# Second-order products on the tensor engine: one 128-row matmul per step of the embedding axis, or two 64-row matmuls

### What is the reference?

```python
e = jnp.stack([tbl_f[ids[:, f]] for f in range(26)], axis=1)            # 2048 x 26 x 32
def _cin_layer(x_prev, x0, W, b):
    return jnp.einsum('bik,bjk,hij->bhk', x_prev, x0, W) + b[None, :, None]
x1 = _cin_layer(e, e, W1, b1)                                            # 128 x 26 x 26 weights
x2 = _cin_layer(x1, e, W2, b2)                                           # 128 x 128 x 26 weights
z = jnp.sum(jnp.concatenate([x1, x2], axis=1), axis=-1)
h = jnp.concatenate([z, dense_ctx], axis=1)
h = jnp.maximum(h @ W_top1 + b_top1, 0.0)
h = jnp.maximum(h @ W_top2 + b_top2, 0.0)
y = h @ W_top3
```

### What does the change do?

Each 128-row matmul of `triples` becomes two matmuls of 64 rows: rows 0 to 63 (samples 0 and 1 of the four) and rows 64 to 127 (samples 2 and 3). Each streams 54 columns of a block diagonal that has two blocks in place of four, and writes its own PSUM bank of `ps_t[n]`. `bd` has half the columns, and `triples_out` reads `ps_t` in the new order with the same number of elements. The second layer's weights no longer borrow the memory of `bd[1]` and have their own.

```diff
+SIDE = QUADS // 2
+SAMPLE_W = 512 // SIDE
-        bd = [sb(f"bd{p}", [P, DIM, QUADS, COLS]) for p in range(2)]
+        bd = [sb(f"bd{p}", [P, DIM, SIDE, COLS]) for p in range(2)]
+        w2t = sb("w2t", [P, FIELDS, P])
...
-        ps_t = [pb(f"ps_t{n}", [P, 1024]) for n in range(2)]
+        ps_t_mem = [pb(f"ps_t{n}", [P, 1024]) for n in range(2)]
+        ps_t = [m[:, :].rearrange("p (q c) -> p q c", c=SAMPLE_W) for m in ps_t_mem]
...
                 return nc.scalar.activation(bd[p][:, :, :, :].rearrange("p r q s -> p r (q s)"),
-                                            ident[:, 0:QUADS * COLS].unsqueeze(1).broadcast_to([P, DIM, QUADS * COLS]),
+                                            ident[:, 0:SIDE * COLS].unsqueeze(1).broadcast_to([P, DIM, SIDE * COLS]),
...
-                last = copy(bd[p][rows, :, q, :], et[p][rows, :, :])
+                last = copy(bd[p][rows, :, q % SIDE, :], et[p][rows, :, :])
...
-                        ps_t[n][row:row + rows, :].rearrange("p (r w) -> p r w", w=RW)[:, :, 0:QUADS * COLS].rearrange(
-                            "p r (q s) -> p s q r", q=QUADS)[:, c0:c0 + count, :, :])
+                        ps_t[n][row:row + rows, :, 0:GR * COLS].rearrange("p q (r s) -> p s q r", s=COLS)[
+                            :, c0:c0 + count, :, :])
...
-                    last = nc.tensor.matmul(
-                        ps_t[n][0:ROWS[n], j * RW:j * RW + QUADS * COLS],
-                        prod[h][:, r - h * HR, BASE[n]:BASE[n] + ROWS[n]],
-                        bd[p][:, r, :, :].rearrange("p q s -> p (q s)"), start=True, stop=True)
+                    for u in range(QUADS // SIDE):
+                        rows = slice(u * SIDE * DIM, (u + 1) * SIDE * DIM)
+                        last = nc.tensor.matmul(
+                            ps_t[n][0:ROWS[n], u * SIDE:(u + 1) * SIDE, j * COLS:(j + 1) * COLS],
+                            prod[h][rows, r - h * HR, BASE[n]:BASE[n] + ROWS[n]],
+                            bd[p][rows, r, :, :], start=True, stop=True)
```

More of the change, by code:

```diff
@@ L79 @@
 GPH = GROUPS // 2
-RW = 512 // 4
+SIDE = QUADS // 2
+SAMPLE_W = 512 // SIDE
 GX = [P, 2 + 2 * HALF, HALF]
@@ L176, in build @@
         cb_own_blocks = cb_own[:, :, :, :].rearrange("p n (i s) c -> p s (n i) c", s=OWN_SLOTS)
-        w2t = bd[1][:, :, :, :].rearrange("p r q s -> p (r q s)")[:, 0:P * FIELDS].rearrange("p (d h) -> p d h", h=P)
         wpack_all = gathered[:, 2:5, :].rearrange("p b f -> p (b f)")[:, 0:WPACK_ALL]
@@ L225, in build @@
         e_ps = ps_e[:, 0:HR * COLS].rearrange("p (r s) -> p r s", s=COLS)
-        last1_ps = [ps_t[m // 2][:, (m % 2) * 512:(m % 2) * 512 + P] for m in range(M1)]
+        last1_ps = [ps_t_mem[m // 2][:, (m % 2) * 512:(m % 2) * 512 + P] for m in range(M1)]
         last2_ps = [ps_1[:, 0:P], ps_e[:, 0:P]]
@@ L229, in build @@
         dense_bank = [ps_z, ps_1, ps_e, ps_s]
-        base_bank = [ps_z[:, :], ps_1[:, :], ps_e[:, :], ps_s[:, :], ps_t[0][:, 0:512], ps_t[0][:, 512:],
-                     ps_t[1][:, 0:512], ps_t[1][:, 512:]]
+        base_bank = [ps_z[:, :], ps_1[:, :], ps_e[:, :], ps_s[:, :], ps_t_mem[0][:, 0:512],
+                     ps_t_mem[0][:, 512:], ps_t_mem[1][:, 0:512], ps_t_mem[1][:, 512:]]
         cw_bank = [ps_z, ps_1]
```

### What did one profiled run look like?

One profiled execution on the slowest core, in us unless ns is written; L12 is line 12 of the kernel. 1 busy time (PEld: TensorE's weight loads), 2 busy tenths in 40 slices (PEclk: granted clock), 3 DMA queues, 4 the chain that ended last, 5 costly groups with the idle time before them and its releaser, 6 DMA issues.

```text
span 508.7 us, 12722 instructions
## 1 busy us (share of the span) xinstructions
PE 462.6 (91%) x4705; PEld 444.8 (87%) x4705; DVE 322.7 (63%) x1451; ACT 361.0 (71%) x889; POOL 319.9 (63%) x327
## 2 busy tenths in 40 slices
PE   2862856887999999999999999999999999999998
PEld 2532756787999999999999999999999999999997
DVE  5289979378776757575757575758585858564000
ACT  5573675754786869696969696877777887879643
POOL 5787887777777777777777777777777770000000
PEclk9796796897999999999999999999999999999999
DMA  8621000332111121212121111111111110000000
GB/s 282 152 50 31 11 11 13 77 72 35 15 18 32 20 34 17 35 17 34 17 35 15 34 17 30 23 23 28 22 31 20 31 19 6 8 3 6 4 6 3
DMA packets 29728, 17.03 MB, mean 33 GB/s; under 512 B 20277, under 2 KB 28645, under 8 KB 29666
## 3 DMA queue, kind: packets, MB, share of 16 engines
q0 software_dynamic: 10240, 5.26, 8.3%
q1 hardware_dynamic: 18994, 9.77, 7.4%
q10 hardware_dynamic: 432, 1.18, 0.8%
HBM read 14.77 MB, written 0.03 MB: 29 GB/s over the span
## 4 chain that ended last, share of the span: by engine, by line
PE 81%; ACT 3%; issue 1%; DVE 0%
PE ps_t L816 36%; PE ps_z L843 20%; PE ps_s L829 7%; PE ps L878 5%; PE ps L868 3%; PE ps L869 3%; PE ps L885 2%; ACT bd L620 1%; PE ps_z L853 1%; ACT tt L620 1%; PE ps L866 1%; PE ps_z L851 1%; PE ps_z L910 1%; PE ps L910 0%; PE ps_t L962 0%
## 5 line engine op out<-in xcount | busy, mean ns | idle before, releaser
L369 POOL DMA_INDIRECT gathered<-in_tbl,idx_all x320 | 319.1, 997 | 100.0 <-issue 97.2
L620 ACT ACTIVATE tt<-ps_t 32x96 f32<-32x96 f32 (+4 forms) x588 | 231.4, 393 | 93.6 <-PE ps_t L816 85.1
L816 PE MATMUL ps_t<-bd,prod 128*109 128x108 f32 (+1 forms) x2048 | 219.3, 264 | 23.2 <-issue 13.5
L816 PEld LDWEIGHTS ps_t<-bd,prod 128*109 128x109 f32 (+1 forms) x2048 | 208.7, 174 | 27.3 <-issue 26.7
L843 PE MATMUL ps_z<-tt,cw 128*128 128x128 f32 x928 | 118.1, 277 | 0.7 <-ACT late L693 0.7
L843 PEld LDWEIGHTS ps_z<-tt,cw 128*128 128x128 f32 x928 | 109.7, 192 | 1.1 <-issue 1.1
L551 DVE TENSOR_TENSOR prod<-et,ps_e 128x16 f32<-128x16 f32 (+3 forms) x832 | 94.3, 189 | 0.0
L557 DVE TENSOR_TENSOR prod<-et,ps_e 128x256 f32<-128x256 f32 (+2 forms) x192 | 81.7, 480 | 1.1
L620 ACT ACTIVATE bd<-et 32x864 f32<-32x864 f32 x64 | 60.1, 940 | 11.3 <-DVE et L522 9.9
L510 DVE TENSOR_REDUCE gathered<-ps_s 128x96 f32<-128x288 f32 x32 | 14.4, 451 | 84.2 <-PE ps_s L829 76.5
L501 DVE TENSOR_SCALAR one_hot<-ids_b,row_no 125x768 bf16<-125x768 f16 x160 | 53.7, 408 | 0.0
(11 more groups left out here) (122 smaller groups left out, 238.7 us busy)
## 6 DMA issues: line engine op xcount, KB each, us to landing
gathered<-in_tbl,idx_all POOLq DMA_INDIRECT x320
ids_b<-hot_ids SPq DMA_DIRECT2D x16, 187.5 KB
late<-tt SPq DMA_DIRECT2D x144, 6.5 KB
bd<-in_w2t SPq DMA_DIRECT2D x2, 832.0 KB, 18.1
late<-in_wt ACTq DMA_DIRECT2D x2, 512.0 KB
tt<-in_hot SPq DMA_DIRECT2D x1, 937.5 KB
gathered<-in_wa SPq DMA_DIRECT2D x1, 840.0 KB, 6.4
tt<-in_wb SPq DMA_DIRECT2D x1, 840.0 KB, 9.2
```

What stands on the lines that cost most here:

```text
L369: pool.indirect_dma_start(out=gathered[:, b, f * DIM:(f + 1) * DIM], out_offset=None, in_=tables[f], in_offset=bass.IndirectOffsetOnAxis(a ...
L620: return nc.scalar.activation(dst, src, ACT.Copy)
L816: last = nc.tensor.matmul(ps_t[n][0:ROWS[n], j * RW:j * RW + QUADS * COLS], prod[h][:, r - h * HR, BASE[n]:BASE[n] + ROWS[n]], bd[p][:, r, ...
```

### What were the times without the change?

| | |
|---|---|
| median of 3 runs | 509.66 us (507.93 to 509.76) |
| the profiled execution's own time | 510.5 us |
| its span | 508.7 us |
| PE busy | 462.6 us (91%), 4705 instructions |
| PEld busy | 444.8 us (87%) |
| ACT busy | 361.0 us (71%) |
| DVE busy | 322.7 us (63%) |
| POOL busy | 319.9 us (63%) |
| chain that ended last, on `triples` (L816) | 36% of the span |
| chain that ended last, on `z2_part` (L843) | 20% of the span |

### Did it help?

New time over old: 1.0497, so slower.

| | before | changed |
|---|---|---|
| median | 509.7 us (507.93 to 509.76, 4 runs) | 534.15 us (533.52 to 536.44, 4 runs) |
| ratio to before | | 1.0497, 95% interval 1.0458 to 1.0535 |
| span of the profiled execution | 508.7 us | 532.0 us |
| start of tile 2's triples | 117.50 us | 123.20 us |
| a steady tile | 26.48 us | 27.77 us |

The change made the kernel 5% slower. The spans differ by 23.3 us: 5.7 us are already lost when the triples of tile 2 begin, and 17.6 us come after that, from 508.7 - 117.5 = 391.2 us to 532.0 - 123.2 = 408.8 us.

A forecast was written before the change was run, and what follows sets the result against it. PE was taken to set the pace, busy all 26.5 us of a steady tile. Changes cost 1.8 us, shorter groups save 0.4: net 1.4 us in each of 14 tiles, 20 us, giving 530 us, range 490 to 665.

The forecast's parts named there:

- the changes between 64-row and 128-row work: PE's steady tile: 14 changes, each exposing up to 164 ns of hidden latency, estimated at 0.13 us, 1.8 us a tile.
- The load binds: Triples groups: weight loads bind at n = 0, nearly at n = 1; shorter streams save 0.4 us a tile.
- Loads of the two halves run side by side: Triples groups: if row-half loads run side by side, a group takes 1.53 us, or 1.37 at n = 1.
- the other case: Triples: loads run one after another, a tile's triples go from 12.0 to about 23 us, end near 665 us.
- The step that failed: Steady tiles on PE's path: net 1.4 us in each of 14 tiles, 20 us, giving 530 us.
- The way to the other side: Triples loads don't bind; PE loses 5 to 6 us a tile until ACT stops it, near 440 us; faster 0.22.

### Why the prediction came true, and where it missed

The prediction was 530 us, with PE's steady tile 1.4 us longer, and 534.15 us was measured against 509.7 before.

- **Main cause: the changes between 64-row and 128-row work.** PE goes from one to the other and back, a change of row mode, 14 times in a tile. 13 of these cost time that was not lost before, 0.145 us each, 1.89 us a tile: with the 64-row pairs replaced by one 128-row matmul of the same 54 columns a tile took 25.88 us instead of 27.77, and the kernel 507.43. With the two halves n back to back, which leaves 8 changes and keeps every matmul, a tile took 27.00 us and the kernel 524.66 us; with 128-row matmuls in that same order a tile took 26.74 us. The prediction had said that latency hidden by the pipeline would show at each change, at most the 164 ns between a record's 260 ns and its step of 96. It put this at 0.13 us without saying how it got from 164 ns to that, and it counted 14 changes where 13 are new; 14 x 0.13 = 1.8 us lies near 1.89 partly by luck. The load after a group started 184 ns after the group's last matmul, where it had been 3 ns before. The Trainium skill, page "TensorEngine Tiling (Array Packing)", section "Key Properties", says that changing the tiling mode drains the tensor engine; the trace agrees, with 0.14 us for an entry, 0.18 for an exit to fp32 matmuls and 0.10 for one to bf16 matmuls.
- **The load binds, so halving the stream frees nearly nothing.** Predicted: 1.53 us a group at n = 0 (109 weight columns) and 1.37 at n = 1 (96). Measured without the change of row mode: 1.53 and 1.36, which gives back 0.48 us a tile. Shown by two runs: full rows with half the stream still took 95.9 ns a record with 109 weight columns, as with the whole stream, and 85.0 with 96, and the changed kernel with loads of 54 instead of 109 columns took 50 ns a pair instead of 96. The Trainium skill, page "TensorE: Matmul & The Clock Gate", section "LDWEIGHTS (loading the stationary operand)", gives a load as its columns / 1.2 in ns, whatever the number of rows. By that a load of 109 columns would be an estimated 91 ns. The runs agree with the slope, 0.83 ns a column between the steps at 96 and 109, and a pair of 64-row loads took the same 95.9 ns as one load of 128 rows; the steps are about 5 ns longer than the page's figure.
- **Loads of the two halves run side by side.** The prediction left this open with 665 us for the other case. They start 7 ns apart, and a pair takes 95.9 ns, the step of one full-row record with the same load and stream.
- **The step that failed: that the added time is 1.4 us in each of 14 tiles and nothing else.** These tiles gave 17.6 us, 1.29 us each. Another 5.7 us arose before tile 2, where the prediction had no term. There the changed kernel's clock was half (1.2 GHz) until 101 us, though PE was busy without a break from 48.8 to 75.9 us; in the kernel before it was full from 58 us until 75 us. With tiles 0 and 1 in full rows but 54 columns it stayed at half and the kernel took 533.79 us; with 108 columns in the same two tiles full clock came at 55 us and it took 526.34. So the short stream behind a long load is what costs those microseconds, not the 64 rows. How many they are is less sure than that: tile 2 began at 117.50 us in the kernel before but at 113.16 in its variant with the halves back to back and the same start-up. The two misses, 18 us for 20 and 6 for 0, partly cancel in the total, and so that 534 came so near 530 is partly luck.
- **The way to the other side was priced wrong.** The prediction's faster case stopped at ACT's 20.7 us and gave 440 us. With loads of 54 weight columns the kernel did get faster, but POOL's 20 gathers at 1.25 us each, counted from start to start, held the last ten tiles at 24.9 us and the kernel took 477.03 us. The page before shows POOL as 63% busy; the 0.30 us between gathers, marked as issue, isn't in that share, and POOL's last gather starts at 419 us in either kernel.

Two points stay open: why the exit to bf16 matmuls is cheaper than the exit to fp32 ones, and why a short stream behind a long load keeps the clock at half in the early part. The runs show that it does, not why.

### What carries over to other kernels?

Before narrowing or splitting a matmul's stream, compare the step of a record with its load: if two shapes with the same stream differ in time by their weight columns, the load is the limit, and a pair of half-height matmuls wins over one full one no more than the stream takes beyond the load (here 92.5 down to 85.0 ns with 96 weight columns, nothing with 109). Count how often PE's fixed order changes between row modes, and charge each with about the latency that a record has beyond its step (here 0.145 us on average, where that latency is 0.164); work of one mode is to be kept together. And when PE's work is made shorter, price the limit by every engine's whole cycle, the gaps between its instructions included, not by its busy time.

### What did the runs show of the hardware that was not expected?

- PE's granted clock does not follow the busy time of the records. From 50 to 60 us it was 0.50 when 54 columns were streamed behind each load of 96 or 109, with PE busy 10.00 of 10.00 us in half rows and 9.04 us in full rows. When 108 were streamed, with the first triples at 50.8 us, it rose to full at 55.1 us, though PE was busy only 8.59 us of those 10. With 54 columns behind loads of 54 it rose at 63 us. With full rows and 54 columns in every tile it rose once early, from 71 to 78 us, so the short stream does not keep it down without exception. Once full, it stayed full in the steady tiles of every kernel, also with the short streams, whose groups there alternate with matmuls of 128 columns. The page "TensorE: Matmul & The Clock Gate" of the Trainium skill, Part 1 "The HAM clock gate", says that the clock is set by how busy the engine is; here a record of the profile that counts as busy was not enough.
- A change of row mode is paid on both sides: 0.14 us on the way in, 0.18 us before fp32 matmuls of full rows and 0.10 before bf16 ones. The kernel before already paid one such break, 201 ns from a matmul with one weight column to the next full-width load, 0.18 us in the tile.
- Within a group the step of a load-bound record follows its weight columns alone: 111.7 ns with 128 (`z2_part`), 95.9 with 109, 85.0 with 96, and 50 for a 64-row pair with 54. That is 0.83 ns a column and about 5 ns more, for full rows and for pairs of half rows alike.
